# Transposing x in tiles of 64 rows, upper and lower rows alternating, in the first four tiles of an attention block

## The chip, the core and the metric

One core of a Trainium2 chip runs the whole program. The time is device microseconds from start to end of one execution; before the change it is 1889.07 us, the median of three runs (1885.61 to 1889.42).

## The reference

A residual attention block on two batches of 2048 rows, width 512, 16 heads of 64, with a bias per head and a key and value shared by all heads:

```python
xn = layernorm(x, g_in)
q = (xn @ Wq).reshape(b, n, H, DH).transpose(0, 2, 1, 3) * scale
kv = xn @ Wkv
k, v = (kv[..., :DH], kv[..., DH:])
k = jnp.concatenate([nk, k], axis=1)
v = jnp.concatenate([nv, v], axis=1)
sim = jnp.einsum('bhid,bjd->bhij', q, k) + bias
sim = jnp.where(causal_mask, neg, sim)
sim = jnp.where(mask_p[:, None, None, :], sim, neg)
attn = jax.nn.softmax(sim, axis=-1)
out = jnp.einsum('bhij,bjd->bhid', attn, v)
out = out.transpose(0, 2, 1, 3).reshape(b, n, INNER) @ Wo
return x + layernorm(out, g_out)
```

The program computes `B, N, DIM, H, DH = 2, 2048, 512, 16, 64`. The mask is causal, so tile t of 128 query rows reads the keys of tiles 0 to t alone.

## The kernel before, in words

**Tiles and rows.** The 2048 positions are 16 tiles of 128. A tile has 32 "rows": one for each head and batch. A row's work is: scores (L823 and L825: two products into one of the `sp` banks), adding the bias with a running minimum on VectorE (L1335), exp on ScalarE (L986), transposing the probabilities on TensorE (L835, `turn_p`), splitting them into a high half in f16 on ScalarE (L936, `p_high`) and a low half on VectorE (L1088, `p_low`), and three products with v for each 128 keys (L859, L861, L863, `times_v`). In tiles 0 to 3 a row is one step; from tile 4 on it is two or more.

**Beside the rows.** A tile's other work is cut into units, which `beside` spreads over the steps: for the next tile the products for q (8 units of 12 products), k and v (L742); for the tile before, the transposes of the attention output (`att`, L794) and its product with Wo (`out`, L742); and for the tile after next the transposes of normalised x (`x`, L761). There are two x units for a tile, one for each batch: four f32 transposes of 128x128 each, into one bank of 512 columns. The high half `xth` is then made by ScalarE (L956, through `high`, L936), the low half `xtl` by VectorE (L1277, through `low`, L1088). The x units are the last of a tile's list. In tile 0 those of tile 1 come first as well. So tiles 0 to 3 do the x of tiles 1 to 5: ten units. Those of tile 0 itself are made in the prologue.

**The order.** Each engine's program is written out step by step. At step s TensorE does `turn_p(s + 3)`, the scores that are due, `times_v(s)` and then the units beside step s. VectorE does the bias additions, `p_low(s + 3)` and then the units beside. All engines run their list in order and wait on semaphores.

**The banks.** Units (the P units of `turn_p` and those beside, in tiles 0 to 3) take the banks of `tp` in turn, in the order in which TensorE reaches them: five banks (0, 1, 2, 3 and 4) until the rows of tile 4 come up, where the turn starts anew at bank 0 with the four banks 0, 1, 2 and 4. `take` (L397) notes who had the bank before, and `bank_free` (L728) makes TensorE wait until VectorE has released that unit. VectorE releases units in order with one semaphore, `unit_free`.

```python
def bank_free(key):
    of, n = had_by[key]
    if of == "unit":
        eng.wait_ge(unit_free, n + 1)
```

Of the kernel before, what the change touches and what calls it, by code (L numbers as in the profile page):

```python
# [2 lines left out]

# [21 lines left out]
P = 128  # L25
DH = 64
# [22 lines left out]
def cond_attention(nc, x, bias, cond, mask, g_in, null_bias, wq, wkv, wo, g_out, out):  # L49
# [11 lines left out]
    with ExitStack() as ctx:  # L61
# [261 lines left out]
        COST = {"x": 4, "q": 12, "k": 12, "v": 24, "att": 4, "out": 24}  # L323
        PROLOGUE = BESIDE[-2:] + [u for u in BESIDE if u[0] in "qkv"]
        EPILOGUE = [u for u in BESIDE if u[0] in ("att", "out")]
        UQ = H // 2
        assert (B, H, CO, D) == (2, 16, 8, 512)

        number = {(0, *u): n for n, u in enumerate(PROLOGUE)}
        apart = set()  # L330
        unit_of, beside = {}, {step: [] for step in range(BEGIN, len(steps))}
        units, sides = len(PROLOGUE), 0
        first_unit = units
        for t in range(QT):
            theirs = ([(t + 1, *e) for e in PROLOGUE if e[0] != "x"] if t + 1 < QT else []) + (
                [(t + 2, *e) for e in PROLOGUE if e[0] == "x"] if t + 2 < QT else []) + (
                [(t - 1, *e) for e in EPILOGUE] if t > 0 else [])
            theirs.sort(key=lambda e: BESIDE.index(e[1:]))
            if t == 0:
                theirs = [(1, "x", b) for b in range(B)] + theirs  # L340
            start_at = first_step[STEPS * t + (0 if t + 1 < QT else 9)]
            end_at = first_step[STEPS * t + (STEPS - (3 if t < APART_FROM else 1) if t + 1 < QT else 23)]
            total, before = sum(COST[e[1]] for e in theirs), 0
            for e in theirs:
                cost = COST[e[1]]
                at = start_at + before * (end_at - start_at) // total
                before += cost
                if t < APART_FROM:
                    beside[at].append((e, 0, cost))
                    continue  # L350
                apart.add(e)
                number[e] = sides
                sides += 1
                room = max(1, start_at + before * (end_at - start_at) // total - at - 2)
                for k in range(room):
                    if k * cost // room < (k + 1) * cost // room:
                        beside[at + k].append((e, k * cost // room, (k + 1) * cost // room))
        for step in range(-AHEAD, len(steps)):
            if step + AHEAD in pe_group:
                if step + AHEAD >= first_step[STEPS * APART_FROM] and APART_FROM not in unit_of:  # L360
                    unit_of[APART_FROM] = units
                unit_of["p", step + AHEAD] = units
                units += 1
            for e, lo, hi in beside[step]:
                if e not in apart:
                    number[e] = units
                    units += 1
        opening = {first_step[BODY * n] for n in range(1, TURNS * QT)}
# [47 lines left out]
        for step in range(BEGIN, len(steps)):  # L416
# [8 lines left out]
            for q in scores_at(step):  # L425
                take(("piece", q), "piece", banks[counts["piece"] % len(banks)])
            for e, lo, hi in beside[step]:
                if e not in apart:
                    take(("unit", number[e]), "unit", ("tp", groups[counts["unit"] % len(groups)]))
        before_apart = max(n for n in range(apart_unit) if bank_of["unit", n] == ("tp", APART))  # L430
# [4 lines left out]
        def unit_bank(n):  # L435

            return psum(bank_of["unit", n])
# [7 lines left out]
        def side_bank(t, kind, i):  # L445

            if (t, kind, i) == (QT - 1, "att", TURNS - 1):
                return tp[:, 0, :]
            return tp[:, APART, :] if (t, kind, i) in apart else unit_bank(number[t, kind, i])

        def is_full(t, kind, i):
            return side_full if (t, kind, i) in apart else unit_full
# [274 lines left out]
        def _(eng):  # L727
# [18 lines left out]
            def other(t, kind, i, lo, hi):  # L746

                n = number[t, kind, i]
                dst = side_bank(t, kind, i)
                if lo == 0:  # L750
                    if (t, kind, i) not in apart:
                        bank_free(("unit", n))
                    elif n == 0:
# [3 lines left out]
                if kind == "x":  # L757
                    if lo == 0:
                        eng.wait_ge(xn_ready, B * t + i + 1)
                    for c in range(lo, hi):  # L760
                        ins = nc.tensor.transpose(dst[:, c * P:(c + 1) * P], xin[:, i, c * P:(c + 1) * P], ident[:, :])  # L761
                elif kind == "q":
                    if i == 0 and lo == 0:
# [40 lines left out]
                                   [(a[:, b, c, :], w[:, c, cols])  # L804
                                    for c in range(CO) for a, w in ((ath, woh), (ath, wol), (atl, woh))], lo, hi)
                if hi == COST[kind]:
                    ins.then_inc(is_full(t, kind, i), 1)

            def last_out(b, lo, hi):

# [113 lines left out]
        def _(eng):  # L924
# [13 lines left out]
            def other(t, kind, i):  # L938
# [13 lines left out]

                    eng.wait_ge(y_out, 16 * t)
                eng.wait_ge(is_full(t, kind, i), n + 1)
                if kind == "x":
                    ins = high(xth[:, :, i, :], src.rearrange("p (c q) -> p c q", c=C))  # L956
                elif kind == "q":
                    for odd in range(2):
# [7 lines left out]
                    ins = high(ath[:, :, 2 * i:2 * i + 2, :], src.rearrange("p (b c q) -> p b c q", b=B, c=2))  # L966
                else:
                    ins = high(y[:, i // 2, i % 2 * D // 2:(i % 2 + 1) * D // 2], src[:, 0:D // 2])
                ins.then_inc(is_high(t, kind, i), 1)

            def null_weights(t, it):
                eng.wait_ge(null_shift, it + TURNS * t + 1)
# [106 lines left out]
        def _(eng):  # L1079
# [191 lines left out]
            def other(t, kind, i):  # L1271
# [1 line left out]
                n = number[t, kind, i]  # L1273
                src = side_bank(t, kind, i)
                eng.wait_ge(is_high(t, kind, i), n + 1)
                if kind == "x":
                    ins = low(xtl[:, :, i, :], src.rearrange("p (c q) -> p c q", c=C), xth[:, :, i, :])  # L1277
                elif kind == "q":
                    for odd in range(2):
# [15 lines left out]
                else:  # L1295
                    b = i // 2
                    ins = nc.vector.bn_stats(yhalf[:, b, i % 2, :], src[:, 0:D // 2])
                    if i % 2 == 1:
                        link(ins)
                        ins = nc.vector.bn_aggr(yst[:, b, :], yhalf[:, b, :, :].rearrange("p a s -> p (a s)"))  # L1300
                ins.then_inc(is_free(t, kind, i), 1)

            def inverses(n):

# [136 lines left out]
```

## Time and profile before

| | before |
|---|---|
| median of 3 runs | 1889.07 us |
| the profiled execution's own time | 1893.5 us |
| its span, first to last instruction | 1891.4 us |
| TensorE, VectorE, ScalarE, GpSimd busy | 1724.1, 1637.3, 1394.9, 887.1 us |
| mean granted TensorE clock, of full | 0.98 |

How to read it: the rows of this kernel give microseconds from the start of the span. PE is TensorE, PEld its weight loads, DVE is VectorE, ACT ScalarE, POOL GpSimd. A matmul's duration includes its way through the array, so matmuls that follow one another overlap in the rows: their pace is read from their starts. An idle time is put down to the engine that came last.

### The profile page before, as it was taken

How to read it: one execution, taken by the hardware profiler on the slowest of the kernel's cores; microseconds unless marked ns; L12 is line 12 of the kernel's file. 1: busy time of each engine (PE TensorE's matmuls, PEld its weight loads, DVE VectorE, ACT ScalarE, POOL GpSimd, SP SyncE). 2: the span in 40 equal slices, each digit the busy share in tenths (PEclk: the TensorE clock that was granted, in tenths of full speed). 3: DMA queues.
4: the chain of work that ended last, by engine and by line, in shares of the span. 5: the costliest groups of instructions: out<-in, count | busy, mean ns of one | idle time of the engine just before them, and what ended most of it. 6: DMA issues, size and time to landing. Idle time of an engine off the chain costs nothing.

```text
span 1891.4 us, 60094 instructions
## 1 busy us (share of the span) xinstructions
PE 1724.1 (91%) x22934; PEld 1382.0 (73%) x22934; DVE 1637.3 (87%) x4345; ACT 1394.9 (74%) x2897; POOL 887.1 (47%) x1262
## 2 busy tenths in 40 slices
PE   3689998898989999999998999998999999999997
PEld 2478776677778777777776777776877777787785
DVE  7687888788888979889898898898999998999996
ACT  3587777677777768787787777776888787878784
POOL 3254433232322217676675655564565445446444
PEclk9799999999999999999999999998999999999999
DMA  4033332232322317788778777677567567666752
GB/s 141 28 92 85 85 97 86 72 101 79 106 81 91 113 49 174 170 177 193 160 160 180 164 176 167 155 181 135 150 165 183 149 148 170 146 162 165 164 160 68
DMA packets 324830, 251.96 MB, mean 133 GB/s; under 512 B 276225, under 2 KB 282881, under 8 KB 321538
## 3 DMA queue, kind: packets, MB, share of 16 engines
q1 hardware_dynamic: 322464, 239.39, 51.9%
q10 hardware_dynamic: 2082, 8.73, 2.3%
q8 instruction: 184, 3.01, 0.7%
q14 instruction: 100, 0.82, 0.1%
HBM read 164.18 MB, written 8.39 MB: 91 GB/s over the span
## 4 chain that ended last, share of the span: by engine, by line
PE 60%; DVE 19%; issue 9%; ACT 7%; DMA 4%; POOL 1%; DVEq 0%; POOLq 0%; SPq 0%; ACTq 0%
PE tp L742 16%; PE tp L835 13%; DVE ps L1335 8%; PE sp L823 6%; PE sp L825 6%; PE op L859 5%; PE op L863 4%; PE op L861 4%; DVE ptl L1088 4%; ACT ps L986 2%; DMA pt<-hl 2%; PE tp L825 2%; PE tp L823 2%; DVE qa L1088 2%; ACT pth L936 2%
## 5 line engine op out<-in xcount | busy, mean ns | idle before, releaser
L936 ACT ACTIVATE pth<-tp 128x512 f16<-128x512 f32 (+3 forms) x1024 | 518.5, 514 | 254.2 <-PE tp L835 227.8
L1088 DVE SCALAR_TENSOR_TENSOR ptl<-tp,pth 128x512 f16<-128x512 f32 (+3 forms) x1024 | 597.8, 584 | 6.7 <-ACT pth L936 5.0
L835 PE MATMUL tp<-ident,ps 128*128 128x128 f32 x3328 | 550.1, 279 | 28.5 <-ACT ps L986 24.4
L986 ACT ACTIVATE ps<-ps,lifted 128x1152 f32<-128x1152 f32 (+7 forms) x256 | 417.5, 1631 | 8.3
L859 PE MATMUL op<-v,pth 128*128 128x64 f16 x3328 | 395.9, 194 | 25.7 <-DVE ptl L1088 24.8
L835 PEld LDWEIGHTS tp<-ident,ps 128*128 128x128 f32 x3328 | 381.2, 142 | 45.6 <-DVE ptl L1088 21.2
L859 PEld LDWEIGHTS op<-v,pth 128*128 128x128 f16 x3328 | 309.6, 99 | 139.0 <-DVE ptl L1088 67.3
L1335 DVE CUSTOM_DVE_ANT_0 ps<-sp,bs,rowmin 128x512 f32<-128x512 f32 (+3 forms) x515 | 339.9, 660 | 62.4 <-PE sp L825 33.9
L863 PE MATMUL op<-v,ptl 128*128 128x64 f16 x3328 | 392.9, 193 | 0.0
L861 PE MATMUL op<-v,pth 128*128 128x64 f16 x3328 | 392.3, 193 | 0.0
L664 POOL CAST hl<-ps 128x512 f16<-128x512 f32 x256 | 156.7, 612 | 466.1 <-ACT ps L986 463.2
L823 PE MATMUL sp<-k,qa 128*128 128x512 f16 (+3 forms) x985 | 349.3, 355 | 26.5 <-DVE rowmin L1335 26.2
L861 PEld LDWEIGHTS op<-v,pth 128*128 128x128 f16 x3328 | 303.0, 98 | 72.3 <-issue 2.1
L1335 DVE CUSTOM_DVE_ANT_0 ps<-sp,bs,nsn 128x512 f32<-128x512 f32 (+3 forms) x470 | 323.3, 688 | 35.7 <-PE sp L825 21.4
L825 PE MATMUL sp<-k,qb 65*128 65x512 f16 (+3 forms) x985 | 351.1, 357 | 0.0
L665 POOL TENSOR_TENSOR hl<-ps,hl 128x512 f16<-128x512 f32 x256 | 297.4, 1162 | 21.1
L863 PEld LDWEIGHTS op<-v,ptl 128*128 128x128 f16 x3328 | 300.3, 98 | 0.0
L986 ACT ACTIVATE ps<-ps,rowmin 128x128 f32<-128x128 f32 (+7 forms) x256 | 197.1, 770 | 3.2 <-DVE rowmin L1335 3.2
L1335 DVE CUSTOM_DVE_ANT_0 ps<-tp,bs,rowmin 128x512 f32<-128x512 f32 (+3 forms) x253 | 155.1, 613 | 14.6 <-PE tp L825 5.9
L588 POOL TENSOR_SCALAR_AFFINE_SELECT bs<-bs 128x128 f32<-128x128 f32 x256 | 74.9, 296 | 167.3 <-DMA bs<-in_fside_16xSxS 166.7
L742 PE MATMUL tp<-woh,ath 128*128 128x256 f16 (+1 forms) x488 | 135.5, 278 | 16.5 <-DVE atl L1088 16.5
L742 PE MATMUL tp<-xth,wqh 128*128 128x256 f16 x512 | 142.9, 279 | 8.0 <-DVE wql L1088 6.8
(151 smaller groups left out, 3518.2 us busy)
## 6 DMA issues: line engine op xcount, KB each, us to landing
bs<-in_fside_16xSxS SPq DMA_DIRECT2D x16, 1024.0 KB, 5.6
bs<-in_fside_16xSxS SPq DMA_DIRECT2D x16, 960.0 KB, 5.1
bs<-in_fside_16xSxS SPq DMA_DIRECT2D x16, 896.0 KB, 4.9
bs<-in_fside_16xSxS SPq DMA_DIRECT2D x16, 832.0 KB, 5.2
bs<-in_fside_16xSxS SPq DMA_DIRECT2D x16, 768.0 KB, 4.9
bs<-in_fside_16xSxS SPq DMA_DIRECT2D x16, 704.0 KB, 5.0
bs<-in_fside_16xSxS SPq DMA_DIRECT2D x16, 640.0 KB, 4.8
bs<-in_fside_16xSxS SPq DMA_DIRECT2D x16, 576.0 KB, 4.8
```

What stands on the lines that cost most here:

```text
L665: nc.gpsimd.tensor_tensor(low, p, high, ALU.subtract).then_inc(split_ready, 1)
L742: ins = nc.tensor.matmul(dst, a, m, start=i == 0, stop=i == len(pairs) - 1, skip_group_check=True)
L823: nc.tensor.matmul(dst, qa[:, t % 2, h, b, :], k1[:, b, a:e], start=True, stop=False, skip_group_check=True)
L825: nc.tensor.matmul(dst, qb[0:DH + 1, t % 2, h, b, :], k2[0:DH + 1, b, a:e], start=False, stop=True, skip_group_check=True).then_inc(scores ...
L835: ins = nc.tensor.transpose(unit_bank(n)[:, i * P:(i + 1) * P], ps[:, row % ROWS, kb * P:(kb + 1) * P], ident[:, :])
L859: nc.tensor.matmul(dst, ph[:, a], v[:, kb, b, 0, :], start=at == 0 and i == 0, stop=False, skip_group_check=True)
L861: nc.tensor.matmul(dst, ph[:, a], v[:, kb, b, 1, :], start=False, stop=False, skip_group_check=True)
L863: ins = nc.tensor.matmul(dst, pl[:, a], v[:, kb, b, 0, :], start=False, stop=last and kb == keys(step)[-1], skip_group_check=True)
L936: return nc.scalar.activation(dst, src, ACT.Copy, scale=scale)
L986: nc.scalar.activation(ps[:, row % ROWS, 0:(t + 1) * P], ps[:, row % ROWS, 0:(t + 1) * P], ACT.Exp, bias=most, scale=-1.0, accum_out=rsum[ ...
L1088: return nc.vector.scalar_tensor_tensor(out=dst, in0=src, scalar=scale, in1=hi_half, op0=ALU.mult, op1=ALU.subtract)
L1335: nc.vector.tensor_tensor_reduce(ps[:, row % ROWS, a:e], piece_bank(q)[:, 0:e - a], bias_row(t, h, a, e), -1.0, least, ALU.add, ALU.min, r ...
```

## The change

x units of tiles 0 to 3 are marked `halved`. Each of their four 128x128 transposes becomes two of 64 rows: rows 0 to 63 of the tile and rows 64 to 127, alternating. The upper rows go to one bank, the lower rows to the bank beside it, 256 columns in each. ScalarE and VectorE then read both banks in one instruction. A halved unit counts as two in the numbering and in the semaphores, and takes two neighbouring banks; where the turn stands at the last of the five, that one is left out and the pair starts at bank 0.

```diff
-                    for c in range(lo, hi):
+                    for c, r in itertools.product(range(C), range(2)) if (t, kind, i) in halved else ():
+                        rows = slice(r * DH, (r + 1) * DH)
+                        ins = nc.tensor.transpose(row_halves(t, kind, i)[:, r, c, :],
+                                                  xin[rows, i, c * P:(c + 1) * P], ident[rows, rows])
+                    for c in range(lo, hi) if (t, kind, i) not in halved else ():
                         ins = nc.tensor.transpose(dst[:, c * P:(c + 1) * P], xin[:, i, c * P:(c + 1) * P], ident[:, :])
...
             for e, lo, hi in beside[step]:
+                if e in halved:
+                    if counts["unit"] % len(groups) == len(groups) - 1:
+                        counts["unit"] += 1
+                    take(("unit", number[e] - 1), "unit", ("tp", groups[counts["unit"] % len(groups)]))
                 if e not in apart:
                     take(("unit", number[e]), "unit", ("tp", groups[counts["unit"] % len(groups)]))
...
+        def row_halves(t, kind, i):
+
+            at = bank_of["unit", number[t, kind, i]][1]
+            assert bank_of["unit", number[t, kind, i] - 1][1] == at - 1
+            return tp[:, at - 1:at + 1, 0:4 * DH].rearrange("p r (c q) -> p r c q", q=DH)
...
                 if lo == 0:
+                    if (t, kind, i) in halved:
+                        bank_free(("unit", n - 1))
                     if (t, kind, i) not in apart:
                         bank_free(("unit", n))
...
-                if kind == "x":
+                if (t, kind, i) in halved:
+                    ins = high(xth[:, :, i, :].rearrange("p c (r q) -> p r c q", r=2), row_halves(t, kind, i))
+                elif kind == "x":
                     ins = high(xth[:, :, i, :], src.rearrange("p (c q) -> p c q", c=C))
...
-                if kind == "x":
+                if (t, kind, i) in halved:
+                    ins = nc.vector.tensor_tensor(
+                        xtl[:, :, i, :].rearrange("p c (r q) -> p r c q", r=2), row_halves(t, kind, i),
+                        xth[:, :, i, :].rearrange("p c (r q) -> p r c q", r=2), ALU.subtract)
+                elif kind == "x":
                     ins = low(xtl[:, :, i, :], src.rearrange("p (c q) -> p c q", c=C), xth[:, :, i, :])
```

No instruction changes its place in any engine's list. The banks do, and with them whom TensorE waits for. This is what the numbering and `take` give, with x0 and x1 for a tile's two x units, P60 for the P unit of row 60, and "out 3" for the last `out` unit. From P128 on a row has more than one P unit, and P128 to P130 count steps.

| place | unit | bank before | it had | bank after | it had |
|---|---|---|---|---|---|
| start | x0 (tile 1) | 1 | v | 1, 2 | v, P0 |
| start | x1 (tile 1) | 2 | P0 | 3, 4 | P1, P2 |
| end of tile 0 | x0 | 0 | P26 | 2, 3 | P26, P27 |
| | x1 | 2 | P28 | 0, 1 | P29, P30 |
| | P32 | 3 | P29 | 2 | x0 |
| end of tile 1 | x1 | 4 | out 3 | 0, 1 | P62, P63 |
| | P64 | 0 | P61 | 2 | x0 |
| end of tile 2 | x1 | 1 | out 3 | 0, 1 | P94, P95 |
| | P96 | 2 | P93 | 2 | x0 |
| end of tile 3 | x1 | 3 | out 3 | 0, 1 | P126, P127 |
| | P128 | 0 | P126 | 0 | x1 |
| | P129 | 1 | P127 | 1 | x1 |

TensorE at the end of tile 2, before: value products, the x units, P96, scores.

```order
L863 MATMUL op<-v,ptl 128x64
L761 MATMUL tp<-ident,xin 128x128 x8
L835 MATMUL tp<-ident,ps 128x128 x4
L823 MATMUL sp<-k,qa 128x512
L825 MATMUL sp<-k,qb 128x512
```

The same place now (`xin` is normalised x, `ident` the identity):

```order
L884 MATMUL op<-v,ptl 128x64
L779 MATMUL tp<-ident,xin 128x64 x16
L856 MATMUL tp<-ident,ps 128x128 x4
L844 MATMUL sp<-k,qa 128x512
L846 MATMUL sp<-k,qb 128x512
```

Nothing moved: eight transposes to 128 columns became sixteen to 64.

VectorE at the end of tile 2, before, with what it waits for: low half of P95, reciprocals, low halves of x0 and x1, the next row's bias.

```order
L1335 ISA rowmin 128x1
L1088 SCALAR_TENSOR_TENSOR ptl<-tp,pth 128x384 [waits unit_high]
L1306 RECIPROCAL den<-den 128x8 [waits den_ready]
L1088 SCALAR_TENSOR_TENSOR xtl<-tp,xth 128x4x128 [waits unit_high] x2
L1335 ISA ps,rowmin<-sp,bs,nsn 128x512 [waits scores_full,bias_in2,bias_ready]
```

And now:

```order
L1362 ISA rowmin 128x1
L1111 SCALAR_TENSOR_TENSOR ptl<-tp,pth 128x384 [waits unit_high]
L1333 RECIPROCAL den<-den 128x8 [waits den_ready]
L1300 TENSOR_TENSOR xtl<-tp,xth 128x2x4x64 [waits unit_high] x2
L1362 ISA ps,rowmin<-sp,bs,nsn 128x512 [waits scores_full,bias_in2,bias_ready]
```

The order is the same; the low halves of x are read from two banks by a plain subtraction.

## Rows read from the trace of the kernel before

**Rows 1.** The page: busy time, share and instructions; shares of the last chain.

```profile
PE 1724.1 (91%) x22934; PEld 1382.0 (73%) x22934; DVE 1637.3 (87%) x4345; ACT 1394.9 (74%) x2897; POOL 887.1 (47%) x1262
...
PE 60%; DVE 19%; issue 9%; ACT 7%; DMA 4%; POOL 1%; DVEq 0%; POOLq 0%; SPq 0%; ACTq 0%
```

**Rows 2.** Window after tile 2: length, busy PE, PEld, DVE, ACT, POOL, clock, DMA.

```profile
229.00:245.20 16.20, 16.20 (x199) 13.72 (x197) 15.69 (x37) 13.57 (x36) 11.30 (x16) 1.00 0.41 126
```

**Rows 3.** Forms by line: count, ns min/median/max, first and last start.

```profile
L761 PEld LDWEIGHTS tp<-ident,xin x128: 137/141/231, 11.1 to 1540.2; 128*128 128x128 f32 x128
L761 PE MATMUL tp<-ident,xin x128: 272/273/448, 11.1 to 1540.4; 128*128 128x128 f32 x128
...
L742 PE MATMUL tp<-xth,wqh x512: 272/273/421, 24.6 to 1610.1; 128*128 128x256 f16 x171
...
L936 ACT ACTIVATE xth<-tp x32: 576/597/598, 12.2 to 1540.7; 128x512 f16<-128x512 f32 x32
L1088 DVE SCALAR_TENSOR_TENSOR xtl<-tp,xth x32: 639/684/692, 20.5 to 1541.6; 128x512 f16<-128x512 f32 x32
```

**Rows 4.** Timeline of TensorE, end of tile 2: start us, us, what.

```profile
223.34 0.19 PE L863 MATMUL op<-v,ptl 128*128 128x64 f16 x1
223.37 1.07 PE L761 MATMUL tp<-ident,xin 128*128 128x128 f32 x8
224.28 0.60 PE L835 MATMUL tp<-ident,ps 128*128 128x128 f32 x4
```

**Rows 5.** Timeline of VectorE, the same place.

```profile
224.47 0.55 DVE L1088 SCALAR_TENSOR_TENSOR ptl<-tp,pth 128x384 f16<-128x384 f32 x1
...
225.05 1.24 DVE L1088 SCALAR_TENSOR_TENSOR xtl<-tp,xth 128x512 f16<-128x512 f32 x2
```

**Rows 6.** The chain of waits, 223 to 246 us: shares by line, and one piece.

```profile
by line: PE tp L742 34.2%; PE tp L835 23.0%; PE sp L823 11.6%; PE sp L825 11.4%; PE op L859 5.7%; PE op L861 5.6%; PE op L863 5.6%; PE tp L761 3.9%
...
223.53 0.91 PE tp L761 x8
```

**Rows 7.** Timelines of the engines, end of tile 1.

```profile
162.65 1.07 PE L761 MATMUL tp<-ident,xin 128*128 128x128 f32 x8
...
165.52 0.52 PE L835 MATMUL tp<-ident,ps 128*128 128x128 f32 x3
...
163.73 0.42 DVE L1088 SCALAR_TENSOR_TENSOR ptl<-tp,pth 128x256 f16<-128x256 f32 x1
...
163.32 1.08 ACT L936 ACTIVATE xth<-tp 128x512 f16<-128x512 f32 x2
...
165.17 0.21 ACT L986 ACTIVATION_READ_ACCUMULATOR ps<-ps,rowmin 128x1 f32 x1
```

**Rows 8.** Timelines of TensorE and VectorE, end of tile 3.

```profile
296.55 0.60 PE L835 MATMUL tp<-ident,ps 128*128 128x128 f32 x4
...
297.61 0.33 PE L835 MATMUL tp<-ident,ps 128*128 128x128 f32 x1
...
298.84 0.63 PE L835 MATMUL tp<-ident,ps 128*128 128x128 f32 x4 [0.54 <-DVE xtl L1088]
...
296.87 0.69 DVE L1088 SCALAR_TENSOR_TENSOR ptl<-tp,pth 128x512 f16<-128x512 f32 x1
```

**Rows 9.** The chain of waits, end of tile 3.

```profile
297.67 1.16 DVE xtl L1088 x2
```

**Rows 10.** Timelines of TensorE and VectorE, end of tile 0.

```profile
108.27 0.38 PE L835 MATMUL tp<-ident,ps 128*128 128x128 f32 x2
...
108.21 0.69 DVE L1088 SCALAR_TENSOR_TENSOR xtl<-tp,xth 128x512 f16<-128x512 f32 x1 [0.24 <-ACT xth L936]
```

**Rows 11.** The first pair in TensorE's timeline, and the chain after it.

```profile
56.50 1.94 PE L761 MATMUL tp<-ident,xin 128*128 128x128 f32 x8 [0.69 <-DVE xin L1229]
...
88.35 3.51 POOL qb L707
```

**Rows 12.** The chain of waits in tile 2, after tile 1's end.

```profile
181.34 4.88 DMA bs<-in_fside_16xSxS
```

More of the change, by code:

```diff
@@ L1 @@
+import itertools
 import math
@@ L325, in cond_attention @@
         EPILOGUE = [u for u in BESIDE if u[0] in ("att", "out")]
+        HALVED = ("x",)
         UQ = H // 2
@@ L329, in cond_attention @@
         number = {(0, *u): n for n, u in enumerate(PROLOGUE)}
-        apart = set()
+        apart, halved = set(), set()
         unit_of, beside = {}, {step: [] for step in range(BEGIN, len(steps))}
@@ L349, in cond_attention @@
                     beside[at].append((e, 0, cost))
+                    if e[1] in HALVED:
+                        halved.add(e)
                     continue
@@ L365, in cond_attention @@
                 if e not in apart:
+                    units += 1 if e in halved else 0
                     number[e] = units
@@ L806, in other @@
                 if hi == COST[kind]:
-                    ins.then_inc(is_full(t, kind, i), 1)
+                    ins.then_inc(is_full(t, kind, i), 2 if (t, kind, i) in halved else 1)
             def last_out(b, lo, hi):
@@ L968, in other @@
                     ins = high(y[:, i // 2, i % 2 * D // 2:(i % 2 + 1) * D // 2], src[:, 0:D // 2])
-                ins.then_inc(is_high(t, kind, i), 1)
+                ins.then_inc(is_high(t, kind, i), 2 if (t, kind, i) in halved else 1)
             def null_weights(t, it):
@@ L1300, in other @@
                         ins = nc.vector.bn_aggr(yst[:, b, :], yhalf[:, b, :, :].rearrange("p a s -> p (a s)"))
-                ins.then_inc(is_free(t, kind, i), 1)
+                ins.then_inc(is_free(t, kind, i), 2 if (t, kind, i) in halved else 1)
             def inverses(n):
```

## Prediction

> **What bounds the kernel now.** I read the engine totals and the chain shares first [rows 1]. TensorE is busy 91% of the span, VectorE 87%, and the chain that ended last runs 60% on TensorE and 19% on VectorE. So time on TensorE counts only where the chain lies on it, and the question is where that is at the five places at which x is transposed in halves. The windows come next [rows 2]: right after the end of tile 2, from 229.00 to 245.20 us, TensorE is busy all of 16.20 us at the full clock and VectorE 15.69. Neither has room there. Third come the x transposes [rows 3]: 128 of them in the whole kernel, 32 units of 4, of which the change touches 10. Fourth come the timelines and the chain at each tile's end, below.
>
> I call P95 the unit of row 95's transposes of probabilities, and x0 and x1 the two x units at a tile's end. All numbers are of one profiled execution, which took 1893.5 us with a span of 1891.4; the median of the three runs shown is 1889.07. I work out a difference on the profiled execution and add it to the median.
>
> **What the change does to TensorE's work.** An f32 transpose of 128 columns takes as long (273 ns) as an f16 product of 256 columns [rows 3], and eight of them start within 0.91 us, 0.11 us apart [rows 4]. A half unit moves 64 columns instead of 128, so I take 0.055 us for each. Eight in a row then cost 0.44 us, what four whole ones cost today: a gain of nothing. If upper and lower rows ran at once, a unit would cost 0.22 us. If each load had to wait for the product before it (0.11 us for each half), it would cost 0.88. I take 0.44: the trace has no product on half the rows, and all it shows is that a load (141 ns) runs beside the product before it. Even if both units of all five places were on the path, the gain would be at most 8 x 0.22 + 2 x 0.44 = 2.6 us (the first two run at half clock).
>
> The Trainium skill (TensorEngine Tiling (Array Packing), Key Properties) says that tiles of different rows load and multiply in parallel, and that a change of tiling mode drains TensorE. By its first half a unit would cost 0.22, and the sum below would be 4.2 in place of 4.6; by its second half it would be more. No row of this trace shows either.
>
> ScalarE and VectorE read the same 512 elements per partition from two banks instead of one. I take today's 0.60 and 0.64 to 0.69 us [rows 3].
>
> **What it does to the banks.** This is the part that costs. The units rotate over five banks, and each x unit now takes two. The table in the section on the change shows who had the bank. x1 used to wait for a unit four or more back, long free. Now it waits for the tile's last P unit, whose high half and low half ScalarE and VectorE have only just made, and the next P unit waits for x0 itself. I go through the places.
>
> Tile 2's end [rows 4, 5]. x0 starts at 223.37, x1 0.45 later, at 223.82, P96 at 224.28. P95 is released when VectorE ends its low half: 224.47 + 0.55 = 225.02. So x1 starts 1.20 us later than now. P96 needs x0's bank. VectorE starts x0's low half at 225.05 and ends it 0.64 later: 225.69. So P96 starts 1.41 us later than at 224.28. The length of x1's transposes hardly matters here, since they end (225.02 + 0.44) before 225.69. The chain of waits is TensorE without a break from 223.5 to 246 [rows 6], x transposes, P96, then the q products (L742) of the next tile. Behind P96 stand the scores, the value products and these q products; VectorE and ScalarE wait for the scores and P. Nothing gives the 1.41 back: **+1.41**.
>
> Tile 1's end [rows 7]. x1 starts at 163.10 (half of the eight) and would wait for P63, released at 163.73 + 0.42 = 164.15: 1.05 later. The next stop of TensorE is P66 at 165.52, and it comes from ScalarE: its x halves at 163.32 run without a gap into the high half of P64 and the exp whose end (165.38) P66 waits for. ScalarE gets x1 1.05 late, so exp and P66 are 1.05 late: **+1.05**.
>
> Tile 3's end [rows 8]. Here the rotation starts anew with row 128, at bank 0, which x1 has just taken. x1 waits for P127: 296.87 + 0.69 = 297.56. Its transposes end, with 0.17 us of tail, at 298.2, the high half (0.60) at 298.8, the low half (0.64) at 299.45. Today VectorE's two low halves end at 298.83, and the chain runs over them to P130 at 298.84 [rows 8, 9]. P128 and P129 now wait for x1: P128 starts at 299.5 in place of 296.55. From P128 to P130 TensorE has about 1.25 us of work (P128, value products, P129 at 297.61, value products, without the gap ahead of P129), so P130 starts at 300.75 in place of 298.84: **+1.9**.
>
> Tile 0's end [rows 10]. P32 started at 108.27 and now waits for x0's low half, which ends at 108.21 + 0.69 = 108.90, 0.63 later. But TensorE next waits for ScalarE anyway, which had work of its own, and gets P32 some 0.15 late: **+0.2**.
>
> The first pair, at 56.50 us [rows 11]: the eight take 1.94 us, against 1.07 at the full clock. Their banks were released long before. The chain between 58 and 94 us runs over a bias load and GpSimd (3.51 us at 88.35), which owe nothing to x: **0**.
>
> **The sum**: 0.2 + 1.05 + 1.41 + 1.9 = 4.6 us slower. Bounds: with halves at once, x1's transposes are 0.2 shorter where they are on the path (tiles 1 and 3): 4.2. With a unit at 0.88 us they are 0.44 longer at the same two: 5.4. A drain of TensorE when the kind of tile changes is bounded below by 0 and above by the tail of a product, 0.19 - 0.03 = 0.16 us [rows 4]; there are six stretches, twelve changes, 1.9 us, of which those ahead of x0 at the ends of tiles 1 to 3 and those behind x1 at tile 2 lie within the new waits. That leaves up to 1.3. So the mechanism gives 4.2 to 6.7 if nothing is recovered.
>
> **The rivals.**
> - *The lost time is given back* (not slower). After a stall of TensorE its buffers are fuller: scores for two pieces, P units, exp four rows ahead. If the next long wait is for a bias load or for GpSimd, which the change does not delay, it shortens. For it: after tile 1 the chain passes through a bias load of 4.88 us [rows 12]. Against it: the load can only start when VectorE has read the head before it, and VectorE is then late too, and after tile 2 the chain is TensorE alone. It decides from 0.8 us on: more than that given back puts 4.6 under 3.8. Half of tile 1's and tile 3's terms given back is 1.5 us: 3.1 slower, within 0.2%; all of both: 1.6 slower.
> - *The halves run at once and the waits cost little*: the gain of up to 2.6 us would meet at least the 0.2 of tile 0. Since at tile 2 x stands in the chain with 0.91 us, up to 0.45 is won there. Time: 0 to 2 us faster, still within 0.2%. To be seen as faster it would need 3.8, more than every x unit on the path could give. Against it: the bank of P95 is not free before 225.02 whatever TensorE does.
> - *The tiles cost more than they save* (slower still). The two kinds of tile drain TensorE and loads stand behind products: 0.44 us on each of 10 units (0.88 on the first two at half clock) is 5.3, and 1.9 of drains. If two thirds of it are on the path, 4.8 on top of 4.6: 9.4 slower. Against it: at three of the five places TensorE waits for a bank beside it.
> - *The change does nothing*: the halves as fast as the whole ones, and the bank waits off the path. Within 0.2%, and it goes with the first rival.
>
> **How the numbers follow.** A measurement of this kernel can tell about 0.2%, 3.8 us, from no change. My forecast, the bank waits with little given back, has 0.62: 4.6 us, so 1889.07 + 4.6 = 1893.7 us. Its terms rest on single rows, so of its 0.62 I put 0.42 above 3.8 us and 0.20 below. Time given back has 0.20, all within 0.2%. Halves at once with cheap waits has 0.08, of which 0.05 could read as faster by the scatter of runs alone (three runs lie 3.8 us apart). Tiles that cost more have 0.10, all slower. Together: faster 0.05, within 0.2% 0.43, slower 0.52. The range reaches from 1889.3 (nearly all given back) to 1897.7 (all waits, drains, and runs that scatter by 2 us): it leaves out the ends of the second and third rival. The forecast's own range is 1892.5 to 1896.
>
> **What would show it.** In the new profile: x1 starting 1.0 to 1.5 us behind x0 at the ends of tiles 1 to 3, with TensorE idle before it and VectorE's low half of the last P unit as what ended the wait; P96 1.4 us after where it was; P130 1.9 us after; the same distance still there 20 us on. The halves' starts show whether they run at once (0.03 us apart) or in turn (0.055). I am wrong if x1 starts at once, if the distance shrinks by more than 0.8 us until tile 4 is under way, or if a half takes 0.11 us and more.

## The result, and the profile after

| | before | after |
|---|---|---|
| median of the runs | 1888.32 us (6 runs, 1885.61 to 1889.42) | 1894.46 us (6 runs, 1893.56 to 1897.79) |
| ratio after/before, 95% interval | | 1.0039 [1.0029, 1.0049] |
| profiled execution, span | 1893.5, 1891.4 us | 1896.59, 1894.5 us |

The change made the kernel slower, by 6.1 us between the medians; the ratio gives 7.4 us (5.5 to 9.3). The forecast was +4.6. A second profile of the kernel before, taken with the experiments, has a span of 1883.7 us. It lies below the first one by 1.3 us in tile 0 and by 6.5 more between rows 400 and 408, and within 0.1 us of it in every step across the ends of tiles 1 to 3. The code is the same, so these differences are no effect of an edit: I compare places, not spans, and take this second profile as the base. The 6.5 us come with the clock, as the windows of the first and the second profile over these rows show (length; busy PE, PEld, DVE, ACT, POOL; granted clock; DMA share; GB/s):

```profile
1294.60:1334.20 39.60, 34.15 (x422) 26.40 (x421) 30.70 (x81) 24.60 (x47) 16.09 (x22) 0.83 0.56 120
1294.60:1334.20 39.60, 36.91 (x515) 28.88 (x513) 36.14 (x100) 29.37 (x55) 18.71 (x26) 0.96 0.54 142
```

The page after, busy time and chain shares:

```profile
PE 1723.8 (91%) x22974; PEld 1380.2 (73%) x22974; DVE 1637.8 (86%) x4345; ACT 1396.4 (74%) x2897; POOL 888.3 (47%) x1262
...
PE 59%; DVE 19%; issue 9%; ACT 7%; DMA 3%; POOL 2%; DVEq 0%; SPq 0%; POOLq 0%; ACTq 0%
```

Against [rows 1] nothing stands out: 40 more matmuls, and TensorE busy 0.3 us less. Totals over 1900 us don't show a few idle stretches. The forms of the halved transposes (L779, which was L761), with what its engine waited for, do:

```profile
L779 PEld LDWEIGHTS tp<-ident,xin x80: 134/140/226, 56.6 to 299.0; 64*128 64x128 f32 x80
L779 PE MATMUL tp<-ident,xin x80: 221/260/367, 56.6 to 299.1; 64*128 64x64 f32 x80
its engine sat idle before it (us, times) until:
  DVE ptl L1111: 8.6, 7
```

VectorE's low half of a P unit (L1111) is what ended the waits in front of halved transposes. The 8.6 us in seven gaps count matmuls (PE) and their weight loads (PEld) each for themselves; the matmuls alone waited three times, 1.05, 1.20 and 1.46 us, 3.7 us together. TensorE's timeline at tile 2's end:

```profile
223.47 0.46 PE L779 MATMUL tp<-ident,xin 64*128 64x64 f32 x8
225.14 0.46 PE L779 MATMUL tp<-ident,xin 64*128 64x64 f32 x8 [1.20 <-DVE ptl L1111]
225.76 0.66 PE L856 MATMUL tp<-ident,ps 128*128 128x128 f32 x4 [0.16 <-DVE xtl L1300]
```

and VectorE's:

```profile
224.49 0.55 DVE L1111 SCALAR_TENSOR_TENSOR ptl<-tp,pth 128x384 f16<-128x384 f32 x1
...
225.06 0.64 DVE L1300 TENSOR_TENSOR xtl<-tp,xth 128x512 f16<-128x512 f32 x1
```

In [rows 4] the eight whole transposes began at 223.37 and P96 followed at 224.28. Now x1 waits until 224.49 + 0.55 = 225.04 for the bank of P95, and P96 until 225.06 + 0.64 = 225.70 for the bank of x0. This is the forecast wait, row for row.

The same at tile 1's end, where P64 is the third row:

```profile
160.23 0.46 PE L779 MATMUL tp<-ident,xin 64*128 64x64 f32 x8
161.74 0.46 PE L779 MATMUL tp<-ident,xin 64*128 64x64 f32 x8 [1.05 <-DVE ptl L1111]
162.36 0.64 PE L856 MATMUL tp<-ident,ps 128*128 128x128 f32 x3 [0.16 <-DVE xtl L1300]
163.77 0.88 PE L856 MATMUL tp<-ident,ps 128*128 128x128 f32 x3
```

Look at the last two: the same three transposes take 0.64 us, then 0.88. The windows say why: a granted clock of 0.55 is mostly the 1.2 GHz level (0.50), a clock of 1.00 the 2.4 GHz level.

```profile
160.00:162.30 2.30, 1.16 (x23) 0.86 (x21) 2.30 (x8) 1.37 (x4) 0.38 (x1) 1.00 0.00 0
162.30:166.10 3.80, 3.74 (x26) 2.89 (x26) 2.41 (x8) 2.77 (x7) 0.66 (x1) 0.55 0.56 178
```

And tile 3's end, TensorE and then ScalarE:

```profile
296.92 0.46 PE L779 MATMUL tp<-ident,xin 64*128 64x64 f32 x8
298.85 0.46 PE L779 MATMUL tp<-ident,xin 64*128 64x64 f32 x8 [1.46 <-DVE ptl L1111]
300.86 1.12 PE L856 MATMUL tp<-ident,ps 128*128 128x128 f32 x4 [1.55 <-DVE xtl L1300]
...
302.42 0.46 PE L856 MATMUL tp<-ident,ps 128*128 128x128 f32 x1
...
303.56 1.09 PE L856 MATMUL tp<-ident,ps 128*128 128x128 f32 x4
...
302.01 0.60 ACT L957 ACTIVATE pth<-tp 128x512 f16<-128x512 f32 x1 [2.01 <-PE tp L856]
302.50 0.82 ACT L1009 ACTIVATE ps<-ps,rowmin 128x640 f32<-128x640 f32 x1
```

```profile
300.00:302.00 2.00, 1.14 (x9) 1.08 (x10) 0.69 (x1) 0.00 (x1) 1.58 (x5) 0.50 0.59 155
302.00:304.00 2.00, 1.96 (x27) 1.77 (x25) 0.98 (x2) 1.57 (x4) 0.00 (x0) 0.50 1.02 375
304.00:306.00 2.00, 2.00 (x19) 1.39 (x18) 0.32 (x1) 0.60 (x1) 0.29 (x1) 0.50 0.17 60
306.00:310.00 4.00, 4.00 (x57) 3.33 (x55) 3.61 (x10) 3.10 (x9) 1.96 (x4) 0.99 0.02 4
```

x1 waits 1.46 us for P127 and P128 1.55 us for x1, as forecast. Then come two things that I had not forecast. TensorE runs at half clock from 300 to 306 us (P128's four transposes take 1.12 us, against 0.60 in [rows 8]). And P130 (303.56) stands behind the exp at 302.50, which stands in ScalarE's queue behind the high half of P128 (302.01), before which ScalarE was idle for 2.01 us until P128 was there.

A kernel of this shape is best compared place by place. This is the start of ScalarE's exp of a row of queries (tile t is rows 32t to 32t+31), as distance to the base profile in us; each distance is one subtraction of two rows of a timeline. The columns are the changed kernel and eight of the experiments below (pair: e7_shared_pair; 0to2: e11; start: e6; start+turn: e12):

```
row     after banks_only tile3_only filler turn_at_2 pair  0to2  start  start+turn
 32     -1.24   -0.33       0.90    -0.95   -1.01    0.60  0.88  -0.88   -1.08
 58     -1.25   -2.21       1.00    -1.44    0.52    0.90  0.50   0.66    0.14
 66      0.03   -1.03       1.01    -0.24    1.70    1.09  1.68   0.66    0.14
 72      1.22   -1.21       1.01    -0.43    1.51    1.40  2.96   0.66    0.14
 96      1.36    0.48       1.02     0.99    4.36    1.40  4.28   2.31    1.51
 98      2.80    1.93       1.03     2.44    5.81    1.58  5.73   2.31    1.51
128      3.16    2.64       1.74     2.45    5.82    2.18  4.80   2.32    2.14
130      7.86    7.05       6.43     5.58    8.33    2.36  4.80   5.42    2.20
192      7.81    8.61       6.72     5.63    8.27    2.40  5.28   5.66    2.45
```

A step between two rows is the cost of what lies between them. In the changed kernel: tile 1's end +1.28 (rows 58 to 66) and +1.19 (66 to 72), tile 2's end +1.44 (96 to 98), tile 3's end +4.70 (128 to 130), together 8.6 us. The steps +1.28, +1.44 and +4.70 are repeated, within 0.3 us, by every kernel that has their cause and the same clock; the +1.19 comes in some only (below). The drift between them is not repeated: equal code drifts differently (before against itself: 1.27 us from row 12 on). Part of the drift is the clock too. From 199 to 207 us the granted clock is 0.79 in banks only, turn at 2, 0to2 and start+turn and 1.00 in the base and all others, and just these four move 1.3 to 1.7 us further from the base between rows 84 and 90. The two profiled executions also lie at opposite ends: the base took 1885.7 us, 2.6 below the median of before, and the one of after 1896.6, 2.1 above its own. So I don't subtract spans; 6.1 against 8.6 is a difference that drift of this size can make.

### The profile page after: what moved, and what is told of

It is laid out like the page before. It is cut to its first block, busy times and chain, and to the rows that moved or that the text cites. A ratio compares the mean times of both kernels' runs of the same rounds, so it can differ in the third digit from the quotient of the medians.

```text
span 1894.5 us, 60194 instructions
## 1 busy us (share of the span) xinstructions
PE 1723.8 (91%) x22974; PEld 1380.2 (73%) x22974; DVE 1637.8 (86%) x4345; ACT 1396.4 (74%) x2897; POOL 888.3 (47%) x1262
## 4 chain that ended last, share of the span: by engine, by line
PE 59%; DVE 19%; issue 9%; ACT 7%; DMA 3%; POOL 2%; DVEq 0%; SPq 0%; POOLq 0%; ACTq 0%
PE tp L757 15%; PE tp L856 13%; DVE ps L1362 8%; PE sp L844 6%; PE sp L846 6%; PE op L880 5%; PE op L884 4%; PE op L882 4%; DVE ptl L1111 4%; ACT ps L1009 3%; DVE qa L1111 2%; DMA pt<-hl 2%; ACT pth L957 2%; PE tp L844 2%; PE tp L846 2%
## 5 line engine op out<-in xcount | busy, mean ns | idle before, releaser
L1111 DVE SCALAR_TENSOR_TENSOR ptl<-tp,pth 128x512 f16<-128x512 f32 (+3 forms) x1024 | 598.5, 585 | 8.9 <-ACT pth L957 7.1
```

The costliest lines, as they stand in the source:

```text
L1111: return nc.vector.scalar_tensor_tensor(out=dst, in0=src, scalar=scale, in1=hi_half, op0=ALU.mult, op1=ALU.subtract)
```

## The experiments

Edits are against the changed kernel. Each was timed beside the kernel before, and its ratio carries a 95% interval; one was only profiled. "Step" is the one of the table above.

**The kernel before, again** (c0_before; no edit). To learn how far two profiles of equal code differ.

> The kernel before, unchanged, as a second profile of it. The row-by-row distance of the change's profile to the first one shows steps that sit at no x unit: 2.5 us ahead within tile 0, and 6.3 us regained in tile 11, where the first profile fell back. Theory: both are scatter of single executions, so this profile differs from the first by as much at such places and by nothing (under 0.2 us) at the ends of tiles 1, 2 and 3; ratio 1.000. Rival: the 2.5 us in tile 0 belong to the change, then this profile shows no such step.

1888.59 us, ratio 1.0005 [0.9996, 1.0013]: no change, as it must be. It gave the base profile, and the warning above.

**The banks without the halves** (e1_banks_only): numbers, banks, waits and increments as in the change, but four whole transposes into one of the two banks.

```diff
-  for c, r in itertools.product(range(C), range(2)) if (t, kind, i) in halved else ():
-      ins = nc.tensor.transpose(row_halves(t, kind, i)[:, r, c, :], ...)
+  for c in range(lo, hi):
+      ins = nc.tensor.transpose(dst[:, c * P:(c + 1) * P], xin[:, i, c * P:(c + 1) * P], ident[:, :])
```

> The change's banks and waits (two banks for each x unit, one left out at the turn), but four whole transposes into one bank, as before. Theory (the bank waits cost it all, and the halves win 0.2 us a unit): as slow as the change or up to 0.6 us more, 6.5 to 8 us over the kernel before, ratio 1.0035 to 1.0043; x1 starts 1.0 to 1.5 us after x0's end at the ends of tiles 1 to 3. Rival (the halves cost it: drains, or the reading of two banks): within 1 us of the kernel before.

1896.73 us, ratio 1.0046 [1.0031, 1.0061], which is 8.7 us (5.9 to 11.5); I had expected 6.5 to 8. Steps +1.2, +1.45 and +4.4. The loss is there without a single transpose in halves, so the banks and the waits for them cause it, and the halves do not repay it. The forecast's first claim holds.

**Halves at tile 3's end alone** (e2_tile3_only).

```diff
-  if e[1] in HALVED:
+  if e[1] in HALVED and t == 3:
```

> The change at the end of tile 3 alone (x of tile 5), elsewhere as before. Theory: the whole step seen there in the change's profile, 4.7 us, of which 1.9 is the wait itself and 2.8 the half clock that TensorE runs at after two idle stretches of 1.5 us: 4 to 5.3 us over the kernel before, ratio 1.0021 to 1.0028. Rival (the forecast's own term, the waits alone; the rest was scatter): 1.9 us, ratio 1.0010.

1892.91 us, ratio 1.0033 [1.0020, 1.0047], which is 6.2 us by the ratio (3.8 to 8.9), against the 4 to 5.3 that I expected. Its step is +4.7 and the others are 0. So the step at tile 3 stands by itself and is more than half of the 8.6 us of steps. It contradicts my +1.9. The split in the expectation, 1.9 of wait and 2.8 of clock, came out otherwise in the filler kernel below.

**Halves at the other places** (e11_tiles_0_to_2), the counterpart:

```diff
-  if e[1] in HALVED:
+  if e[1] in HALVED and t < 3:
```

> The change without its last place: x of tile 5 (end of tile 3) whole and in one bank each, in banks 2 and 3 as in the kernel before, so P128 waits for P126 again. Theory (the places add up, tile 3's end is 4.7 of them): steps of about 1.0 to 2.4 at tile 1's end and 1.5 at tile 2's, none at tile 3's; 2 to 4 us over the kernel before, ratio 1.0011 to 1.0021. Rival (later work takes up or adds to what the places cost, so they don't add up): within 1 us of the kernel before, or as slow as the change.

1892.64 us, ratio 1.0036 [1.0022, 1.0049]: above what I expected. The step at tile 3 is 0.00 and the one at tile 2 +1.45, as expected. Tile 1's end again cost twice, +1.18 and +1.28, and again TensorE then went on at half clock (P64 starts at 164.10 us); in the base the clock is 1.00 there.

```profile
164.30:168.10 3.80, 3.80 (x27) 2.90 (x26) 2.87 (x7) 2.77 (x8) 0.40 (x1) 0.55 0.68 182
```

The three steps make 3.9 us; 1.3 more come between rows 84 and 90, with the half clock of 199 to 207 us. The steps of the two counterparts add up to those of the change (4.7 + 3.9 = 8.6). Their times do not: 6.2 and 6.8 us by the ratios, 13.0 together, against 7.4 for the change. With intervals of some 2.5 us on each that is more than I can explain.

**A busy TensorE in the new waits** (e3_filler): transposes of the identity into the bank that the rotation leaves out, 9, 10 and 13 ahead of x1 at the ends of tiles 1, 2 and 3, 2 ahead of P64 and 14 ahead of P128. Nothing reads them. All waits stay.

```diff
+  def filler(count, t):
+      eng.wait_ge(unit_free, unit_of["p", STEPS * (t - 1) - 3] + 1)
+      for _ in range(count):
+          nc.tensor.transpose(tp[:, SPARE, 0:P], ident[:, :], ident[:, :])
...
+  if i == 1 and t > 2:
+      filler(FILL_X1[t], t)
...
+  if step in FILL_P:
+      filler(*FILL_P[step])
```

> The change, with identity transposes into the left-out bank wherever TensorE waits at the ends of tiles 1 to 3 (9, 10 and 13 ahead of x1, 2 ahead of P64, 14 ahead of P128; about as long as the waits, results unused). Theory (half clock after idling is a part of the cost): the granted clock stays at full there, the step at tile 3's end falls from 4.7 to about 2 us and at tile 1's end from 2.6 to about 1.1, so 4 to 5 us over the kernel before, 2.5 to 4 less than the change. Rival (the clock falls whatever TensorE does there, or is not what costs): as slow as the change or slower by the fillers' overrun.

Its TensorE at tile 3's end, and ScalarE:

```profile
298.18 0.46 PE L790 MATMUL tp<-ident,xin 64*128 64x64 f32 x8
298.57 1.75 PE L760 MATMUL tp<-ident 128*128 128x128 f32 x14
300.20 0.66 PE L869 MATMUL tp<-ident,ps 128*128 128x128 f32 x4
...
302.44 0.63 PE L869 MATMUL tp<-ident,ps 128*128 128x128 f32 x4 [0.74 <-ACT ps L1022]
...
300.90 0.60 ACT L970 ACTIVATE pth<-tp 128x512 f16<-128x512 f32 x1 [1.55 <-PE tp L869]
301.39 0.82 ACT L1022 ACTIVATE ps<-ps,rowmin 128x640 f32<-128x640 f32 x1
```

```profile
300.00:302.00 2.00, 1.70 (x32) 1.44 (x30) 0.62 (x2) 1.10 (x2) 0.95 (x2) 1.00 0.83 288
```

The clock stays at 1.00 and the four transposes of P128 take 0.66 us instead of 1.12. The step at tile 3 falls from 4.70 to 3.13. This splits the +4.7: about 1.6 us are clock, 3.1 are bank. Tile 1's second step is gone too (-0.19), but that doesn't show that the fillers did it: the kernels with the banks only and with the turn at 2 have no fillers and no such step either. The rows also show where the bank part comes from: TensorE is idle for 0.74 us ahead of P130, until the exp is through, 2.24 us after P128. The whole time moved less than I expected: 1894.76 us, ratio 1.0033 [1.0020, 1.0046], which can be told neither from the change (1.0039) nor from 2.8 us below it (1.0024). I take the split from the profile and leave the total open.

**The turn for tile 4 starts at bank 2** (e4_turn_at_2), so that P128 doesn't get x1's bank:

```diff
-  groups, counts["unit"] = phase(GROUPS, t), 0
+  groups, counts["unit"] = phase(GROUPS, t), 2 if t == APART_FROM else 0
```

> The change, but where the turn over the banks starts anew for the rows of tile 4 it starts at bank 2, so P128 takes a bank of x0 and P130 one of x1, in place of P128 and P129 taking both of x1. Theory (P128 behind x1's whole way through ScalarE and VectorE, with two idle stretches of TensorE, makes the step at tile 3's end): the step falls from 4.7 to about 2 us (P128 about 0.8 us after x1 instead of 2), TensorE stays at the full clock there, 3.5 to 5 us over the kernel before in all, ratio 1.0019 to 1.0027. Rival (x1's own wait for P127 makes it, whoever takes its bank next): the step stays above 4 us and the time that of the change.

P128's wait shrank from 1.55 to 0.16 us and the step from 4.7 to 2.5. About half of the step thus goes with who had P128's bank, a shorter stretch at half clock included. But the 1.46 us wait of x1 stayed, and with it half clock (0.61 and 0.54 from 302 to 306 us), which I had not expected. The total missed: 1898.06 us, ratio 1.0053 [1.0041, 1.0065], not faster than the change. Its profile falls back by 4.1 us from row 192 to row 288, where the others move by +0.3 to +2.7. I have no cause for all of that. The record shows one part: where the turn starts anew for tile 8, its shifted phase costs a wait, as the experiment after the next shows.

**Halves at the first pair alone** (e6_start_only), where x waits for nothing:

```diff
-  if e[1] in HALVED:
+  if e[1] in HALVED and e[0] == 1:
```

> The change at the first pair alone (x of tile 1, at about 56 us), elsewhere as before. The change's profile is 0.4 to 0.5 us ahead of the kernel before in the rows just after it. Theory: the chain then goes on over a bias load and GpSimd, so nothing of it is left: ratio 0.9997 to 1.0003. Rival: it is kept, or the ends of later work move with it: 0.4 us or more faster, and the profile still ahead of the second one of the kernel before at row 100 by 0.4 us.

1889.87 us, ratio 1.0009 [1.0000, 1.0018]. That is above the 0.9997 to 1.0003 of the theory. The exp of row 8 is 0.6 us ahead of the base, that of row 50 0.9 ahead, that of row 58 0.7 behind. No gain is left, but it isn't the bias load and GpSimd of the theory that take it: the profile loses 1.5 us between rows 50 and 58, where the granted clock (138 to 146 us) is 0.57, against 0.79 in the base. Then, at tile 3's end, where nothing is halved in this kernel, a step of +3.1 that I had not expected:

```profile
295.99 1.07 PE L782 MATMUL tp<-ident,xin 128*128 128x128 f32 x8
299.23 1.04 PE L856 MATMUL tp<-ident,ps 128*128 128x128 f32 x4 [2.16 <-DVE xtl L1111]
```

The two extra units at the start shift the rotation for good, the whole x1 at tile 3 falls on bank 0, and P128 stands 2.16 us behind it. Nothing of tile 3's +3.1 needs halves at tile 3. Half clock is a part of it here too: from 299 to 303 us the granted clock is 0.57, against 1.00 in the base, and from P128 to P130 it takes 2.62 us, against 2.24 in the filler kernel.

**The same, with the turn at bank 2** (e12_start_turn_at_2: the edits of the two last experiments together), to test that reading.

> The change at the first pair alone, as in an earlier run, whose profile showed a step of 3.1 us at tile 3's end, where nothing is halved. Theory: the first pair's two banks more shift the turn, so that x1 of tile 3's end sits in bank 0, which the anew turn gives to P128. Here the turn starts at bank 2 instead, so P128 gets P126's bank, P129 x0's and P130 x1's: the step falls from 3.1 to 0.6 us or less; at row 256, where the turn starts anew again, one of 1.4 us may show as in the other kernel with this start. Ratio 0.9998 to 1.0008. Rival (the 3.1 were scatter, or come from something else that the first pair moves): the step stays near 3 us, or comes at another place.

```profile
296.72 0.60 PE L856 MATMUL tp<-ident,ps 128*128 128x128 f32 x4
298.45 0.33 PE L856 MATMUL tp<-ident,ps 128*128 128x128 f32 x1 [0.78 <-DVE xtl L1111]
299.04 0.66 PE L856 MATMUL tp<-ident,ps 128*128 128x128 f32 x4
```

P128 follows the x transposes at once; the step is +0.06 instead of +3.1, and the half clock is gone with it. 1888.17 us, ratio 1.0002 [0.9992, 1.0012]: the kernel before, in time. One number in the rotation is worth 3.1 us at this place. In the whole time it is worth less: the medians of the two kernels lie 1.7 us apart, and their intervals overlap. A part of it comes back as the expectation said it might. Where the turn starts anew for row 256, TensorE now waits for a bank, and the start at bank 0 has no such wait:

```profile
714.33 0.66 PE L856 MATMUL tp<-ident,ps 128*128 128x128 f32 x4 [1.30 <-DVE ptl L1111]
```

From row 256 to 257 the exps of the two kernels with the turn at 2 fall back by 1.0 and 1.5 us against the base, those of the other kernels don't.

**All lower halves behind all upper ones** (e9_in_turn; profiled only): does the alternation matter?

```diff
-  for c, r in itertools.product(range(C), range(2)) if (t, kind, i) in halved else ():
+  for r, c in itertools.product(range(2), range(C)) if (t, kind, i) in halved else ():
```

> The change with the four upper halves of a unit first and then the four lower ones. If upper and lower rows run at once only because they alternate, the eight halves start 0.05 us and more apart and a unit takes 0.44 us and more, against 0.24 to 0.30 in the change. If TensorE overlaps them in any order, nothing changes. The time stays that of the change either way, since x1's length is a small part of it.

```profile
224.06 0.47 PE L779 MATMUL tp<-ident,xin 64*128 64x64 f32 x8
225.74 0.47 PE L779 MATMUL tp<-ident,xin 64*128 64x64 f32 x8 [1.20 <-DVE ptl L1111]
```

0.47 us for eight against 0.46. The starts change (about 13 ns apart in the first pair instead of 3 to 4), the unit does not. So of the two outcomes in the expectation it is the second: TensorE overlaps them in either order. One run, 1897.31 us; its steps are those of the change (+1.28, +1.19, +1.44, +4.71).

**Halves without a further bank** (e7_shared_pair): at the first pair and the ends of tiles 1 to 3 the upper rows of both units go into the first of their two old banks and the lower rows into the second; the units' numbers and banks are those of the kernel before.

```diff
+  def shared(t, i):
+      at = bank_of["unit", number[t, "x", 0]][1]
+      return tp[:, at:at + 2, i * 4 * DH:(i + 1) * 4 * DH].rearrange("p r (c q) -> p r c q", q=DH)
```

> Halves without a bank more: at the start and at the ends of tiles 1 to 3, x0 and x1 share the two banks that they had before (upper rows of both in one, lower rows of both in the other), and ScalarE and VectorE begin x0 when x1's part before them is done; x at the end of tile 0 as in the kernel before. Theory (the banks cost it, the halves win some 0.2 us a unit and two drains cost less than that): no wait for a bank at x1, the steps of 1 to 4.7 us gone, 0 to 1 us faster than the kernel before, ratio 0.9995 to 1.0000, and the profile's step at each place between -0.4 and +0.3. Rival (the halves, or two changes of the kind of tile, cost something of their own): 1 us and more slower, steps of +0.3 and more at each place.

```profile
223.52 0.71 PE L776 MATMUL tp<-ident,xin 64*128 64x64 f32 x16
224.16 0.66 PE L853 MATMUL tp<-ident,ps 128*128 128x128 f32 x4
```

Here the halves are seen undisturbed: P96 starts 0.64 us after x, where it was 0.91 [rows 4]. Still the time is 1887.20 us, ratio 1.0005 [0.9995, 1.0015], and the steps are +0.2 and another +0.3 (tile 1, rows 58 to 66 and 66 to 72), +0.2 and +0.2. TensorE gains 0.27 us per pair, but ScalarE can begin x0 only when x1's transposes are through, and the places end on ScalarE and VectorE. It confirms from the other side that without the waits for banks the 8.6 us of steps shrink to 0.9, and in this arrangement halves bring no gain. An arrangement in which ScalarE begins x0 as early as before and no bank is added wasn't run.

One bank for both halves of a unit, or the pair of banks 4 and 0, wasn't tried.

## Why the prediction was right, and where its sizes were off

Right in sign and cause; the time, 1894.46, came 0.8 us above the forecast of 1893.7. But the sum agrees better than its terms deserve, and by luck in part: the kernel before is at 1888.32 in this measurement, so the difference is 6.1 to 7.4 us where 4.6 was forecast. The forecast had no term for the clock at all.

- **Tile 2's end, +1.41**: measured +1.44, with each wait where it was put, and +1.45 in both kernels that keep it without halves or without tile 3. The next tile gave nothing back (row 128: 3.16).
- **Tile 1's end, +1.05**: the step to row 66 measured +1.28 (x1 idle for 1.05, P64 for 0.16). What the term lacked is the clock: another +1.19 to +1.28 in the three profiles in which TensorE then fell to half clock (the change, halves in tiles 0 to 2, in turn), none in the three where it did not (banks only, filler, turn at 2).
- **Tile 3's end, +1.9**: measured +4.70. x1's and P128's waits were right (P128 began 2.01 us behind x1, 1.94 by the forecast). The step that failed is "From P128 to P130 TensorE has about 1.25 us of work". TensorE's work is not what P130 waits for: it waits for the exp of its row on ScalarE, and ScalarE runs in order behind the high half of P128. With full clock the way from P128 to P130 is 2.24 us (filler), 1.0 more than forecast; 1.9 and 1.0, with 0.14 by which the fillers hold up x1, make nearly all of the 3.1. Half clock adds 1.6. The kernel before could have shown it: there P130 starts 2.29 us after P128 [rows 8], and only the wait for VectorE is written beside it, because that ended last, at 298.83. But ScalarE's exp ended just before, at 298.69:

```profile
297.29 0.60 ACT L936 ACTIVATE pth<-tp 128x512 f16<-128x512 f32 x1
297.76 0.84 ACT L986 ACTIVATE ps<-ps,rowmin 128x640 f32<-128x640 f32 x1
298.48 0.21 ACT L986 ACTIVATION_READ_ACCUMULATOR ps<-ps,rowmin 128x1 f32 x1
```

The forecast left out the gaps ahead of P129 and P130, as time that a late P128 would use up, and did not ask what ScalarE would be doing once P128 came late.
- **Tile 0's end, +0.2**: between rows 32 and 36 the four profiles with full clock there show +0.13 to +0.18 (banks only, filler, turn at 2, halves in tiles 0 to 2), so the term was right. The change's profile shows +0.7 and the halves in turn +1.5, and in both TensorE is at half clock there (0.51 from 104.60 to 108.10 us, 0.54 from 105.00 to 112.50). P32 does wait for x0's low half, 0.48 us in the filler's profile.
- **The first pair, 0**: ahead by 0.2 to 0.6 us at row 8 in all seven profiles that have the change there. In time nothing of it shows (1889.87 us with this pair alone), so the term stands. That the chain over a bias load and GpSimd takes it isn't shown: the profile with this pair alone loses its lead later, at half clock.
- **The halves, 0.44 us a unit**: measured 0.24 from the first start to the last and 0.30 from unit to unit. So they run at once, and the lower bound of the forecast (0.22) was near. It made no difference, since P96 and P128 wait for banks and not for the transposes. The Trainium skill (TensorEngine Tiling (Array Packing), Key Properties) has tiles of different rows work in parallel, and this case's trace agrees: an x8 row of 0.46 us, of which one product is 0.22, leaves 0.24 for eight starts. Its drain at a change of mode was not measured by itself: in the shared pair sixteen halves, with the step into them and out of them, held up P96 by 0.64 us.
- **Time given back**: the rival fell. From row 72 until tile 4 was under way (row 140) the distance to the base did not shrink. Later it does in places, by 1.4 us up to row 266 and by 1.7 between rows 304 and 312, but the first profile of the kernel before does so there too, by 1.8 and 1.9.
- **The sum**: 4.6 forecast, 8.6 by the steps, 6.1 by the medians, 7.4 by the ratio. The 7.4 and the 8.6 are outside the mechanism's own 4.2 to 6.7. The missed terms are the exp at tile 3's end (1.0) and the clock (1.6 there, 1.2 at tile 1's end); that the time still landed near the forecast is luck.

What stays open: whether the filler kernel is 2.8 us (1.6 + 1.2) below the change in time, why the times of the two counterparts don't add up, what decides whether the clock falls after a wait, and the part of the drift that the clock doesn't explain. The intervals of single kernels are 2 us and more to either side and cannot settle it.

## What to carry to other kernels

When an operation takes one more bank of a rotation, price it by who had each bank: list for the units behind it whose last reader frees theirs, and follow also what is queued behind the late unit on the engine that reads it (here an exp on ScalarE behind a high half: 1.0 us more than TensorE's own work). When a wait shows one releaser, look which other one would have ended it a tenth of a microsecond earlier. A rotation that starts anew at a fixed bank depends on where the turn before ended; a shift of it by two cost 3.1 us at tile 3's end, half clock included, and one number took that back, for 1.0 to 1.5 us at the next start of the turn. And an idle stretch of TensorE may cost a second time after it ends, through the clock: read the granted clock behind each new wait before you add up the waits.

## What was not expected of the hardware

- At tile 3's end, two idle stretches of 1.46 and 1.55 us were followed by the 1.2 GHz level (0.50) until 306 us, worth 1.6 us. Filled with transposes of the identity, the same stretches left the clock at 1.00. The clock fell there in all six profiles with new waits of 1.4 to 2.2 us and no fillers (the change, banks only, tile 3 alone, turn at 2, first pair, in turn), and in none of the others.
- It isn't a matter of one idle stretch's length alone: at tile 2's end 1.20 us idle left the clock up. At tile 1's end 1.05 us were followed by 0.55 in the changed kernel and by 1.00 in the one with the turn at 2, which is the same program up to there.
- The same program has its stretches at half clock in different places in different executions: 0.83 against 0.96 over 39.6 us in the two profiles of the kernel before, with 6.5 us between them afterwards.
- The last of eight transposes of 64 f32 rows starts 0.24 to 0.26 us after the first at the full clock, in either order of issue, the last of four whole ones 0.36 us after. Sixteen in a row held up the next unit by 0.64 us, eight whole ones by 0.91.
